# One relu, one sigmoid and one product per item over four shared PSUM banks, with the edges of the bins written by ScalarE

## The chip, the cores and the metric

The kernel runs on one core of a Trainium2 chip. The time is device microseconds of one execution. A core has five engines that run side by side and meet only at semaphores: TensorE (PE, with PEld for its weight loads), VectorE (DVE), ScalarE (ACT), GpSimd (POOL) and SyncE (SP), which here only issues DMAs. PSUM has eight banks of 512 fp32 columns, 128 partitions each; matmuls write there.

## What is computed

```python
def _histc_argmax(x):                       # per image and channel
    flat = x.reshape(B * C, H * W)
    in_range = (flat >= 0.0) & (flat <= 255.0)
    idx = jnp.clip((flat * (NUM_BINS / 255.0)).astype(jnp.int32), 0, NUM_BINS - 1)
    hist = jnp.zeros((B * C, NUM_BINS)).at[rows, idx].add(in_range.astype(jnp.float32))
    return hist.argmax(axis=-1).reshape(B, C)

dominant = _histc_argmax(x)                 # x: (16, 64, 256, 256) fp32
att = (jnp.floor(x).astype(jnp.int32) != dominant[:, :, None, None]).astype(x.dtype)
a = einsum('bchw,oc->bohw', att, conv1_w) + conv1_b
a = relu(bn1(a))
a = einsum('bchw,oc->bohw', a, conv2_w) + conv2_b
return x * sigmoid(bn2(a))
```

There are 16 images of 64 channels and 65536 pixels. For each channel the fullest of 256 bins is found; the pixels outside it give a 0/1 map, which goes through two 1x1 convolutions (64 to 64 channels, 64 to 1) and scales x.

## The kernel before

**Two passes over x.** x is read twice. The first pass builds a histogram of every channel as matmuls of one-hot codes, the second computes the output with the bins that the first has found. An image has 16 items in either pass (ITEMS). An item of the first pass is four channels (128x2048 values), an item of the second is 2048 columns of both halves of the image for all 64 channels (128x2048, one half in partitions 0 to 63 and one in 64 to 127). There are 256 items in each pass.

**One pipeline of steps.** Everything is one software pipeline. Step t works on item t - lag of each stage: load for the first pass (lag 0), its preparation (2), one-hot codes (3), histogram matmuls (4), the rest of the histogram (5), totals (6), load for the second pass (20), halves (21), convolutions (22), output (23). Each engine runs its own list of such steps in its own order, four steps to a loop body (two on TensorE), and waits on semaphores for the others. So steps 0 to 21 have no convolution, steps 23 to 259 have all of it (237 steps), and from step 260 on only the second pass is left for the last 16 to 18 items, of which the 16 of image 16 need the bins of that image, decided at step 261. This last part is called the tail here.

**Second pass of an item.** ScalarE writes `halves` (L295: twice x plus `edge`, the bin's bound, as int16), VectorE turns it into the 0/1 map `att` (`attention`, L416). The convolutions are done in two halves s = 0, 1 of 1024 columns. For each: TensorE `conv1(s)` makes 12 matmuls (three bf16 parts of the weights) into the two banks `pre`, ScalarE `relu(s)` (L283) writes `hidden`, TensorE `conv2(s)` makes 4 fp32 matmuls (8 in the trace) into the two banks `logit`, ScalarE `sigmoid(s)` (L275) writes `gate`, VectorE `product(s)` (L411) multiplies x by it in place, and SP stores 2 x 256 KB. The half s = 0 is finished in the step of the convolutions, the half s = 1 has its `conv2`, `sigmoid` and `product` in the next step. `pre` and `logit` hold one half each, so `conv1` waits for the relu before it and `conv2` for the sigmoid before it.

**First pass beside it, in each step.** VectorE: twelve one-hot instructions (`high_words`, `low_words`, L393), `low` and `quanta` (L465, L467), the shift `high` (L478), `parts` (L495). ScalarE: `evict(1)` of the previous item, `quanta`, `high` mask, `evict(0)`, `parts`, `low` (L303, L313, L324, L338, L341). TensorE: two halves of 128 matmuls (L520) and `select` (L532).

**Once per image** (the second step of a quad, `j == 1`): `decision` on VectorE (L418 to L439) waits for the totals, reduces them to the bins `kbin` and writes them four times as `edge` (four instructions of 32x1, L438), which `halves` on ScalarE waits for. In the main loop it stands under `dve.If`.

**The queue of SP** is in order. In each step: the load for the second pass (it waits until the item four before has been stored, since there are four x2 buffers), the load for the first pass (it waits for ScalarE's `quanta` and `high`), then the stores.

## Time and profile before

| | |
|---|---|
| Time, median of 3 runs | 3441.65 us (3437.14 to 3444.62) |
| Time of the profiled execution | 3447.56 us |
| Its span, first to last instruction | 3445.7 us |
| VectorE busy | 3288.2 us, 95% |
| ScalarE busy | 3225.2 us, 94% |
| TensorE busy | 3090.7 us, 90% |
| DMA moved | 806.43 MB, mean 234 GB/s |
| Longest shares of the chain that ended last | VectorE 69%, issue 19%, TensorE 8% |

The shares are means over the whole span. They have to be read by stretch: the start without convolutions, the long middle, and the tail.

### The profile page before, as it was taken

Reading aid. Unit: us, or ns where it says so; the run is one execution under the profiler, and the core shown is the slowest. Engines: PE = TensorE matmul, PEld = TensorE weight load, DVE = VectorE, ACT = ScalarE, POOL = GpSimd, SP = SyncE. Lnnn points to the kernel's source line nnn. Section 1 sums busy time; section 2 is a strip of 40 time slices with the busy share of each in tenths; the row PEclk is TensorE's granted clock in tenths of the full one; section 3 lists DMA queues with packets and bytes.
Section 4 is the critical chain, followed back from the end, with each engine's and each line's share of the span. In section 5 each row is a group of like instructions: output and inputs, shape, how many; then the busy total and the mean of one; then the engine's idle time right before and its main releaser. Section 6 shows DMA issues by size and latency. Waiting matters only on the chain.

```text
span 3445.7 us, 186070 instructions
## 1 busy us (share of the span) xinstructions
PE 3090.7 (90%) x80896; PEld 2415.4 (70%) x80896; DVE 3288.2 (95%) x5051; ACT 3225.2 (94%) x2818; POOL 0.9 (0%) x5
## 2 busy tenths in 40 slices
PE   5889899999999999899999999999899999999975
PEld 5877777777777777777777777777677777777731
DVE  8989999999999999999999999999999999999943
ACT  6679999999999999999999999999999999999976
POOL 0000000000000000000000000000000000000000
PEclk9999999999999999999999999999999999999988
DMA  3268888888888888888888888888888888888888
GB/s 128 99 175 235 243 242 248 241 250 236 248 249 234 253 229 250 247 244 248 236 251 234 254 247 232 254 237 248 244 242 248 238 248 231 255 247 237 225 224 231
DMA packets 258951, 806.43 MB, mean 234 GB/s; under 512 B 29281, under 2 KB 29409, under 8 KB 226145
## 3 DMA queue, kind: packets, MB, share of 16 engines
q1 hardware_dynamic: 258048, 805.42, 81.4%
q10 hardware_dynamic: 864, 0.50, 0.0%
q8 instruction: 24, 0.39, 0.0%
q14 instruction: 15, 0.11, 0.0%
HBM read 537.37 MB, written 268.44 MB: 234 GB/s over the span
## 4 chain that ended last, share of the span: by engine, by line
DVE 69%; issue 19%; PE 8%; DMA 2%; ACT 1%; SPq 0%; DVEq 0%; ACTq 0%; POOLq 0%
DVE onehot_h L393 28%; DVE onehot_l L393 15%; DVE x L411 9%; PE counts L520 5%; DVE high L478 4%; DVE low L465 4%; DVE quanta L467 4%; DVE att L416 2%; DMA out_y<-x 2%; PE pre L561 2%; PE logit L576 1%; ACT gate L275 1%; DVE parts L495 0%; DVE best L425 0%; DVE sums L421 0%
## 5 line engine op out<-in xcount | busy, mean ns | idle before, releaser
L520 PEld LDWEIGHTS counts<-onehot_l,onehot_h 128*128 128x128 fp8e5 x65536 | 1960.8, 98 | 214.9 <-issue 207.9
L520 PE MATMUL counts<-onehot_l,onehot_h 128*128 128x64 fp8e5 x65536 | 2021.5, 194 | 45.9 <-DVE onehot_l L393 32.8
L393 DVE TENSOR_SCALAR onehot_h<-high 128x2048 uint16<-128x2048 uint16 x2048 | 1293.2, 683 | 10.0 <-PE counts L520 9.9
L411 DVE TENSOR_TENSOR x<-x,gate 128x1024 f32<-128x1024 f32 x512 | 622.8, 1216 | 91.3 <-ACT gate L275 91.3
L561 PE MATMUL pre<-att,w_part 64*64 64x512 bf16 x6144 | 452.4, 397 | 281.9 <-DVE att L416 228.9
L393 DVE TENSOR_SCALAR onehot_l<-low 128x2048 uint16<-128x2048 uint16 x1024 | 656.8, 683 | 0.0
L283 ACT ACTIVATE hidden<-pre,norm 128x1024 f32<-128x1024 f32 x512 | 586.7, 1146 | 59.3 <-PE pre L561 59.2
L275 ACT ACTIVATE gate<-logit,norm 128x1024 f32<-128x1024 f32 x512 | 587.5, 1148 | 17.1 <-PE logit L576 17.0
L576 PE MATMUL logit<-hidden,w 64*64 64x512 f32 x4096 | 562.1, 618 | 5.6 <-issue 3.8
L295 ACT ACTIVATE att<-x,edge 128x2048 int16<-128x2048 f32 x256 | 519.1, 2028 | 20.8 <-DMA x<-in_x 18.1
L341 ACT ACTIVATE low<-low 128x2048 uint16<-128x2048 bf16 x256 | 496.7, 1940 | 7.7 <-DVE low L465 7.7
L324 ACT ACTIVATE high<-x 128x2048 uint16<-128x2048 f32 x256 | 502.2, 1962 | 0.4 <-DVE onehot_l L393 0.4
L313 ACT ACTIVATE quanta<-x 128x2048 int16<-128x2048 f32 x256 | 499.3, 1950 | 2.9 <-DVE high L478 1.8
L561 PEld LDWEIGHTS pre<-att,w_part 64*64 64x64 bf16 x6144 | 154.6, 108 | 399.6 <-issue 343.8
L303 ACT ACTIVATE raw<-counts 128x512 f32<-128x512 f32 x512 | 320.4, 626 | 101.7 <-PE counts L520 101.7
L478 DVE TENSOR_TENSOR high<-high,quanta 128x2048 uint16<-128x2048 uint16 x256 | 311.0, 1215 | 0.1
L532 PEld LDWEIGHTS diag<-raw,sel 128*32 128x32 f32 x4096 | 99.7, 108 | 195.2 <-ACT raw L303 108.0
L576 PEld LDWEIGHTS logit<-hidden,w 64*64 64x64 f32 x4096 | 163.6, 138 | 96.5 <-issue 27.3
L416 DVE TENSOR_SCALAR att<-att 128x2048 bf16<-128x2048 uint16 x256 | 175.1, 684 | 32.0 <-ACT att L295 32.0
L465 DVE TENSOR_SCALAR low<-quanta 128x2048 uint16<-128x2048 uint16 x256 | 175.1, 684 | 0.5
L467 DVE TENSOR_SCALAR quanta<-quanta 128x2048 uint16<-128x2048 uint16 x256 | 174.9, 683 | 0.0
L532 PE MATMUL diag<-raw,sel 128*32 128x128 f32 x4096 | 170.7, 282 | 0.0
(34 smaller groups left out, 300.3 us busy)
## 6 DMA issues: line engine op xcount, KB each, us to landing
x<-in_x SPq DMA_DIRECT2D x256, 1024.0 KB, 5.6
x<-in_x SPq DMA_DIRECT2D x512, 512.0 KB, 6.3
out_y<-x SPq DMA_DIRECT2D x1024, 256.0 KB, 4.1
keys<-in_keys ACTq DMA_DIRECT2D x1, 256.0 KB, 7.2
sel<-in_sel ACTq DMA_DIRECT2D x1, 128.0 KB, 7.1
w_rest<-in_w1t ACTq DMA_DIRECT2D x1, 32.0 KB, 2.4
w<-in_w ACTq DMA_DIRECT2D x1, 32.0 KB, 5.5
x<-in_gather ACTq DMA_DIRECT2D x1, 32.0 KB, 7.1
```

The source lines that it names most:

```text
L275: A.activation(gate[s][:, :], logit[:, :], ACT.Sigmoid, bias=norm[:, 1:2]).then_inc(s_gate, 1)
L283: A.activation(hidden[s][:, :], pre[:, :], ACT.Relu, bias=norm[:, 0:1]).then_inc(s_hidden, 1)
L295: A.activation(att[(j - L_HALVES) % 2][:, :].bitcast(i16), x2[k][:, :], ACT.Identity, scale=2.0, bias=edge[:, 0:1]).then_inc(s_halves, 1)
L313: A.activation(quanta[:, :], src, ACT.Copy, scale=128.0 * bin_scale, bias=-0.5)\
L324: A.activation(high[b][:, :], src, ACT.Sign, scale=-1.0, bias=255.0 + 2.0 ** -16)\
L341: A.activation(low[b][:, :], low[b][:, :].bitcast(bf16), ACT.Copy, scale=2.0 ** 111)\
L393: return V.tensor_scalar(dst, src.rearrange("p (t u) -> p t u", u=U), abs(by), mask, op, ALU.bitwise_and)
L411: V.tensor_tensor(cols, cols, gate[s][:, :], ALU.mult).then_inc(s_product, 1)
L478: V.tensor_tensor(high[bp][:, :], high[bp][:, :], quanta[:, :].bitcast(u16), ALU.logical_shift_left).then_inc(s_high, 1)
L520: last = T.matmul(counts[h][:, WN * g:WN * (g + 1)], oh[:, WM * at:WM * (at + 1)], ol[:, WN * at:WN * (at + 1)], start=t % PACK == 0, stop ...
L561: last = T.matmul(pre[C * k:C * (k + 1), 512 * side:512 * (side + 1)], w_part[n][rows, :], att[b][rows, SUB * s + 512 * k:SUB * s + 512 * ...
L576: last = T.matmul(logit[C * side:C * (side + 1), 512 * k:512 * (k + 1)], w2[rows, :], hidden[s][rows, 512 * side:512 * (side + 1)], start= ...
```

## The change

- The banks `pre` and `logit` (two each) become one tensor `conv` of four banks. `conv1` fills all four (24 matmuls), one `relu` of 2048 columns reads them, `conv2` overwrites them (8 matmuls, 16 in the trace), one `sigmoid` of 2048 columns reads them. `hidden` and `gate` have one buffer of 2048 columns each in place of two of 1024.
- Since the banks are shared, `conv1` waits for the sigmoid of the item before. `conv2` waits for the relu only. `sigmoid` waits for the product of the item before, whose `gate` it overwrites.
- The whole product of an item is one VectorE instruction in the next step (`L_OUT`), and its store is 2 x 512 KB in place of 4 x 256 KB.
- ScalarE writes `edge` itself (`edges`, four activations of 32x1), ahead of `halves`, in the main loop under `act.If`. `decision` on VectorE ends with `kbin`.
- ScalarE's `sigmoid` stands behind `halves`.

```diff
-        pre = pb("pre", [P, SUB], fp32)
-        logit = pb("logit", [P, SUB], fp32)
+        conv_bank = pb("conv", [P, COLS], fp32)
...
-                    def relu(s):
+                    def sigmoid():
                         e = oc.count(j, L_CONV)
-                        act.wait_ge(s_conv1, e * 2 + (s + 1))
+                        act.wait_ge(s_conv2, e + 1)
                         if oc.at_least(j, L_CONV, 1):
-                            act.wait_ge(s_conv2, e * 2 + (s - 1))
-                        A.activation(hidden[s][:, :], pre[:, :], ACT.Relu,
-                                     bias=norm[:, 0:1]).then_inc(s_hidden, 1)
+                            act.wait_ge(s_product, e)
+                        A.activation(gate[:, :], conv_bank[:, :], ACT.Sigmoid, bias=norm[:, 1:2]).then_inc(s_gate, 1)
+
+                    def relu():
+                        act.wait_ge(s_conv1, oc.count(j, L_CONV) + 1)
+                        A.activation(hidden[:, :], conv_bank[:, :], ACT.Relu, bias=norm[:, 0:1]).then_inc(s_hidden, 1)
+
+                    def edges():
+                        act.wait_ge(s_kbin, oc.image)
+                        for q in range(P // R):
+                            A.activation(edge[R * q:R * (q + 1), :], kbin[:, q % 2:q % 2 + 1], ACT.Copy,
+                                         scale=-2.0, bias=-0.5).then_inc(s_edge, 1)
...
-                    def product(s, lag):
-                        e, k = oc.count(j, lag), buf2(j, lag)
-                        dve.wait_ge(s_gate, e * 2 + (s + 1))
-                        cols = x2[k][:, SUB * s:SUB * (s + 1)]
-                        V.tensor_tensor(cols, cols, gate[s][:, :], ALU.mult).then_inc(s_product, 1)
+                    def product():
+                        e, k = oc.count(j, L_OUT), buf2(j, L_OUT)
+                        dve.wait_ge(s_gate, e + 1)
+                        V.tensor_tensor(x2[k][:, :], x2[k][:, :], gate[:, :], ALU.mult).then_inc(s_product, 1)
...
-                        dve.wait_ge(s_kbin, oc.image)
-                        if oc.rep > QUADS + 1:
-                            dve.wait_ge(s_halves, oc.before * ITEMS)
-                        for q in range(P // R):
-                            V.tensor_scalar(edge[R * q:R * (q + 1), :], kbin[:, q % 2:q % 2 + 1], -2.0, -0.5,
-                                            ALU.mult, ALU.add).then_inc(s_edge, 1)
...
-                    def conv1(s):
+                    def conv1():
                         e, b = oc.count(j, L_CONV), (j - L_CONV) % 2
-                        if s == 0:
-                            pe.wait_ge(s_att, e + 1)
-                        if s == 1 or oc.at_least(j, L_CONV, 1):
-                            pe.wait_ge(s_hidden, e * 2 + s)
+                        pe.wait_ge(s_att, e + 1)
+                        if oc.at_least(j, L_CONV, 1):
+                            pe.wait_ge(s_gate, e)
...
-                    def conv2(s, lag):
-                        e = oc.count(j, lag)
-                        pe.wait_ge(s_hidden, e * 2 + (s + 1))
-                        if s == 1 or oc.at_least(j, lag, 1):
-                            pe.wait_ge(s_gate, e * 2 + s)
+                    def conv2():
+                        pe.wait_ge(s_hidden, oc.count(j, L_CONV) + 1)
```

TensorE, one step of the middle with the totals in it. Before:

```order
L561 MATMUL pre<-att,w_part 64x512 x12
L576 MATMUL logit<-hidden,w 64x512 x4
L546 MATMUL totals<-parts,gather 32x64 x8
L520 MATMUL counts<-onehot_l,onehot_h 128x64 x128
L561 MATMUL pre<-att,w_part 64x512 x12
L576 MATMUL logit<-hidden,w 64x512 x4
L532 MATMUL diag<-raw,sel 32x128 x8
L520 MATMUL counts<-onehot_l,onehot_h 128x64 x128
```

TensorE, the same step now:

```order
L558 MATMUL conv<-att,w_part 64x512 x24
L542 MATMUL totals<-parts,gather 32x64 x8
L516 MATMUL counts<-onehot_l,onehot_h 128x64 x128
L571 MATMUL conv<-hidden,w 64x512 x8
L528 MATMUL diag<-raw,sel 32x128 x8
L516 MATMUL counts<-onehot_l,onehot_h 128x64 x128
```

All of `conv1` stands ahead of the first histogram half and all of `conv2` behind it.

VectorE, one step of the middle. Before:

```order
L393 TENSOR_SCALAR onehot_h<-high 128x256x8 x4
L465 TENSOR_SCALAR low<-quanta 128x2048
L467 TENSOR_SCALAR quanta<-quanta 128x2048
L393 TENSOR_SCALAR onehot_h<-high 128x256x8 x2
L411 TENSOR_TENSOR x_3<-x_3,gate 128x1024
L393 TENSOR_SCALAR onehot_h<-high 128x256x8 x2
L478 TENSOR_TENSOR high<-high,quanta 128x2048
L411 TENSOR_TENSOR x_0<-x_0,gate 128x1024
L393 TENSOR_SCALAR onehot_l<-low 128x256x8 x2
L416 TENSOR_SCALAR att<-att 128x2048
L393 TENSOR_SCALAR onehot_l<-low 128x256x8 x2
```

VectorE, such a step now:

```order
L396 TENSOR_SCALAR onehot_h<-high 128x256x8 x4
L463 TENSOR_SCALAR low<-quanta 128x2048
L465 TENSOR_SCALAR quanta<-quanta 128x2048
L396 TENSOR_SCALAR onehot_h<-high 128x256x8 x2
L413 TENSOR_TENSOR x_2<-x_2,gate 128x2048
L396 TENSOR_SCALAR onehot_h<-high 128x256x8 x2
L476 TENSOR_TENSOR high<-high,quanta 128x2048
L396 TENSOR_SCALAR onehot_l<-low 128x256x8 x2
L418 TENSOR_SCALAR att<-att 128x2048
L396 TENSOR_SCALAR onehot_l<-low 128x256x8 x2
```

The product of the item's first half, which stood behind `high` and took a gate of the same step, is gone from there; the one product takes the gate of the step before.

ScalarE at the end of the program, the last item with `halves` and the one before it, with the semaphores each waits for. Before:

```order
L283 ACTIVATE hidden<-pre,norm 128x1024 [waits conv2_done,conv1_done]
L275 ACTIVATE gate<-logit,norm 128x1024 [waits product_ready,conv2_done]
L295 ACTIVATE att<-x_3,edge 128x2048 [waits conv1_done,x2_in3]
L283 ACTIVATE hidden<-pre,norm 128x1024 [waits conv2_done,conv1_done]
L275 ACTIVATE gate<-logit,norm 128x1024 [waits product_ready,conv2_done]
```

ScalarE, the same place now:

```order
L276 ACTIVATE hidden<-conv,norm 128x2048 [waits conv1_done]
L293 ACTIVATE att<-x_3,edge 128x2048 [waits conv1_done,x2_in3]
L272 ACTIVATE gate<-conv,norm 128x2048 [waits product_ready,conv2_done]
L276 ACTIVATE hidden<-conv,norm 128x2048 [waits conv1_done]
L272 ACTIVATE gate<-conv,norm 128x2048 [waits product_ready,conv2_done]
```

Between the relu and the sigmoid of an item there now stands the `halves` of the next.

## Rows read from the trace of the kernel before

**Rows 1.** Windows: us, busy us by engine (instructions), granted clock, DMA share, GB/s.

```profile
500.00:3200.00 2700.00, 2494.87 (x66157) 1961.78 (x66150) 2678.73 (x4106) 2626.67 (x2302) 0.00 (x0) 0.99 0.85 244
3301.00:3441.00 140.00, 83.16 (x648) 26.09 (x648) 53.44 (x51) 102.65 (x83) 0.00 (x0) 0.80 0.85 237
```

**Rows 2.** Waits from 500 to 3200 us: total us, times, longest us.

```profile
DVE x L411 <- ACT gate L275: 15.4, 13, 1.8
```

**Rows 3.** Timeline of a step of the middle: start, us, instruction, idle before it.

```profile
1499.86 0.84 PE L561 MATMUL pre<-att,w_part 64*64 64x512 bf16 x12 [1.03 <-DVE att L416]
...
1500.51 1.05 PE L576 MATMUL logit<-hidden,w 64*64 64x512 f32 x8
...
1500.94 2.49 DVE L393 TENSOR_SCALAR onehot_h<-high 128x2048 uint16<-128x2048 uint16 x4
...
1505.75 1.22 DVE L411 TENSOR_TENSOR x<-x,gate 128x1024 f32<-128x1024 f32 x1
...
1506.89 1.29 DVE L393 TENSOR_SCALAR onehot_h<-high 128x2048 uint16<-128x2048 uint16 x2
...
1509.23 1.22 DVE L411 TENSOR_TENSOR x<-x,gate 128x1024 f32<-128x1024 f32 x1
1510.36 1.29 DVE L393 TENSOR_SCALAR onehot_l<-low 128x2048 uint16<-128x2048 uint16 x2
...
1513.57 2.49 DVE L393 TENSOR_SCALAR onehot_h<-high 128x2048 uint16<-128x2048 uint16 x4
```

**Rows 4.** Timeline around the decision of one image in the middle.

```profile
1656.90 0.16 DVE L432 TENSOR_SCALAR kbin<-kmax 32x2 int32<-32x2 int32 x1
1657.25 0.67 DVE L438 TENSOR_SCALAR edge<-kbin 32x1 f32<-32x1 int32 x4 [0.19 <-DVE kbin L432]
...
1657.95 0.69 DVE L465 TENSOR_SCALAR low<-quanta 128x2048 uint16<-128x2048 uint16 x1
...
1667.10 1.49 PE L561 MATMUL pre<-att,w_part 64*64 64x512 bf16 x12 [3.63 <-DVE att L416]
...
1678.33 1.23 DVE L411 TENSOR_TENSOR x<-x,gate 128x1024 f32<-128x1024 f32 x1 [1.78 <-ACT gate L275]
```

**Rows 5.** Waits from 150 to 500 us.

```profile
DVE x L411 <- ACT gate L275: 7.4, 5, 4.4
```

**Rows 6.** Groups by line, 500 to 3200 us: busy us, mean ns, idle before.

```profile
L283 ACT ACTIVATE hidden<-pre,norm 128x1024 f32<-128x1024 f32 x419 | 481.6, 1149 | 45.8 <-PE pre L561 45.8
...
L295 ACT ACTIVATE att<-x,edge 128x2048 int16<-128x2048 f32 x210 | 426.4, 2030 | 0.0
...
L421 DVE SCALAR_TENSOR_TENSOR sums<-totals,keys 32x256 f32<-32x256 f32 x26 | 9.6, 404 | 0.0
L425 DVE TENSOR_REDUCE best<-sums 32x32 f32<-32x512 f32 x13 | 8.8, 674 | 0.5
```

**Rows 7.** Timeline of the tail.

```profile
3300.11 0.16 DVE L432 TENSOR_SCALAR kbin<-kmax 32x2 int32<-32x2 int32 x1
...
3351.84 1.23 SPq L230 DMA_DIRECT2D x<-in_x  x2
...
3360.59 1.23 SPq L230 DMA_DIRECT2D x<-in_x  x2
...
3414.28 1.49 PE L561 MATMUL pre<-att,w_part 64*64 64x512 bf16 x12 [3.12 <-ACT hidden L283]
...
3415.53 1.85 PE L576 MATMUL logit<-hidden,w 64*64 64x512 f32 x8
```

**Rows 8.** Windows in the tail, columns as in rows 1.

```profile
3335.20:3342.10 6.90, 5.58 (x40) 2.37 (x40) 2.90 (x3) 4.80 (x6) 0.00 (x0) 0.51 0.94 245
3342.10:3345.50 3.40, 1.24 (x20) 0.32 (x12) 0.94 (x2) 3.40 (x3) 0.00 (x0) 1.00 0.68 208
3345.50:3348.90 3.40, 3.37 (x24) 0.95 (x20) 1.22 (x1) 2.37 (x3) 0.00 (x0) 0.50 1.05 228
```

**Rows 9.** DMA issues of the page: count, KB each, median us to landing.

```profile
out_y<-x SPq DMA_DIRECT2D x1024, 256.0 KB, 4.1
```

More of the change, by code:

```diff
@@ L152, in build @@
         att = [sb(f"att{i}", [P, COLS], bf16) for i in range(2)]
-        hidden = [sb(f"hidden{i}", [P, SUB], fp32) for i in range(2)]
-        gate = [sb(f"gate{i}", [P, SUB], fp32) for i in range(2)]
+        hidden = sb("hidden", [P, COLS], fp32)
+        gate = sb("gate", [P, COLS], fp32)
         keys = sb("keys", [P, R, NL * 4], fp32)
@@ L315, in body @@
                     if conv:
-                        relu(0)
-                    if last:
-                        sigmoid(1, L_OUT)
+                        relu()
+                    if not busy and oc.image is not None and j == L_HALVES % STEPS:
+                        edges()
                     if not busy and oc.exists(j, L_HALVES, n1):
@@ L327, in body @@
                         evict(0, L_HIST)
-                    if conv:
-                        relu(1)
-                        sigmoid(0, L_CONV)
+                    if busy and oc.image is not None and j == L_HALVES % STEPS:
+                        if oc.within is None:
+                            edges()
+                        else:
+                            with act.If(oc.within):
+                                edges()
                     if busy and oc.exists(j, L_HALVES, n1):
                         halves()
+                    if conv:
+                        sigmoid()
                     if late:
@@ L556, in conv1 @@
                         pe.sem_inc(conv_begun, 1)
-                        for n in range(3):
-                            for side in range(2):
-                                rows = slice(C * side, C * (side + 1))
-                                for k in range(2):
-                                    last = T.matmul(pre[C * k:C * (k + 1), 512 * side:512 * (side + 1)],
-                                                    w_part[n][rows, :],
-                                                    att[b][rows, SUB * s + 512 * k:SUB * s + 512 * (k + 1)],
-                                                    start=n == 0, stop=n == 2)
@@ new lines, in conv1 @@
+                        last.then_inc(s_conv1, 1)
+                    def conv2():
+                        pe.wait_ge(s_hidden, oc.count(j, L_CONV) + 1)
+                        pe.sem_inc(conv_begun, 1)
+                        for s in range(2):
+                            for k in range(2):
+                                rows = slice(C * k, C * (k + 1))
+                                at = SUB * s + 512 * k
+                                for side in range(2):
+                                    last = T.matmul(conv_bank[C * side:C * (side + 1), at:at + 512], w2[rows, :],
+                                                    hidden[rows, SUB * s + 512 * side:SUB * s + 512 * (side + 1)],
+                                                    start=True, stop=True)
@@ L578, in conv2 @@
                         last.then_inc(s_conv2, 1)
                     if conv:
-                        conv1(0)
-                    if oc.exists(j, L_OUT, n1):
-                        conv2(1, L_OUT)
+                        conv1()
                     if j == 1 and oc.exists(j, L_TOTALS, n1):
@@ L588, in body @@
                     if conv:
-                        conv1(1)
-                        conv2(0, L_CONV)
+                        conv2()
                     if oc.exists(j, L_LATE, n1):
```

51 lines of the change are left out of this document (23 added, 28 removed).

## The prediction, written before the changed kernel was run

> **What bounds the kernel now.** I first read the windows [rows 1]. In the middle, 500 to 3200 us, VectorE is busy 2678.7 of 2700 us, 99.2%; ScalarE 97%, TensorE 92%. So VectorE sets the pace there, and the other two have little to spare. In the tail, 3301 to 3441 us, VectorE is busy 38% and nothing is saturated: there a chain of dependences and the DMA queue set the pace, and the mean granted TensorE clock is 0.80 where it is 0.99 in the middle. Middle and tail need separate sums.
>
> The timeline of one step [rows 3] shows VectorE without a hole: its step begins at 1500.94 and the next at 1513.57, 12.63 us. A term that shortens VectorE's list is worth its full size 237 times, as long as nothing else becomes late. The waits of the middle [rows 2] show what VectorE does lose: 15.4 us in 13 waits of a product for its gate, about once per image. The timeline around a decision [rows 4] shows why. `decision` makes VectorE's `att` late, TensorE stands idle for 3.63 us and then goes on at the lower of its two clocks (12 matmuls of `conv1` take 1.49 us against 0.84 in rows 3), its histogram half delays the convolution behind it, and one step later the product of the first half waits 1.78 us.
>
> **Product, on VectorE in the middle.** A product of 1024 columns holds the engine 1.14 us (1505.75 to 1506.89) and 1.13 us (1509.23 to 1510.36), 2.27 us per item [rows 3]. For one of 2048 columns I need the price of a column: from 256 to 512 columns the fp32 rows go from 404 to 674 ns [rows 6], 1.055 ns each, so 1024 more cost 1.08 us and the long product 1.14 + 1.08 = 2.22 us. Saved: 0.055 us x 237 = **13 us**. Bounds: nothing at all, if a column is a little dearer; and 1.22 - 1.08 = 0.14 us, the whole part of an instruction [rows 3] that its columns don't explain, x 237 = 33 us. I take 13, since the starts in rows 3 show that neighbours overlap and most of that fixed part is hidden already.
>
> A rule bears on this. The Trainium skill, "VectorE: DVE Perf Modes", in "The TRN2 errata", gives an fp32 two-input operation (N + 151)/0.96 ns, which puts a fixed 157 ns on each. Saved in full that would be 0.157 x 237 = 37 us by the page. Its 1024-column figure, 1.224 us, agrees with the 1.22 us in rows 3, but the starts there lie 1.13 apart, so the trace so far speaks against saving it all.
>
> **Decision, on VectorE in the middle.** `kbin` ends at 1657.06 and `low` starts at 1657.95 [rows 4]: the four `edge` instructions and the wait in front hold VectorE 0.89 us. They leave it, in 15 images: **13 us**. On ScalarE they cost four small activations, which I put at 0.2 us each, 0.8 us, between 0.6 us (VectorE's four, 0.67 [rows 4]) and 1.6 us. They are hidden in the middle. ScalarE reaches them about 5 us into VectorE's step and `kbin` is done 4.5 us into it (2.4 of codes, 2.1 of the decision); behind them wait `halves`, the sigmoid, `parts` and `low`, but `att` is only due some 12.5 us into this longer step. ScalarE also gets room: 1024 columns cost 2030 - 1149 = 881 ns there [rows 6], so four instructions of 1.0 us from start to start become two of 1.9, 0.2 to 0.3 us less per step. The condition around them should cost nothing measurable, as the one on VectorE does: in the decision nothing stands idle but 0.19 us.
>
> **Waits for the gate.** Now a product takes the gate of the step before. The sigmoid ends some 9 to 10 us into VectorE's step, and the product that needs it stands 4.8 us into the next, 12.6 us long: 7 to 8 us of reserve against a delay of 1.8 [rows 2, 4]. The 15.4 us should go. With them go part of the 7.4 us at the start [rows 5], where TensorE is late for another reason and also keeps VectorE waiting at the histogram. TensorE's idle time at a decision stays near 2.8 us (3.63 less 0.89), so its clock will still fall at most decisions, which delays `evict(0)` and through it ScalarE's whole order. I leave 3 us for that and 4 at the start: 15.4 + 7.4 - 7 = **16 us**. Bounds: 8 and 22 us.
>
> **New waits in the middle.** `conv1` waits for the gate of the item before: done 2 us before TensorE is there. `conv2` stands behind the histogram half, 4 us long, and the relu is done before it. The sigmoid waits for the product of the item before, which ends 7.1 us into VectorE's step, just when ScalarE gets there. Behind it on ScalarE are queued `parts`, `low`, `evict(1)`, `quanta`, and VectorE waits for `quanta` 2.4 us into its next step. Around this ring: sigmoid 2.0, `parts` 0.2, `low` 2.0, `evict(1)` 0.5, `quanta` 2.0, then VectorE's `low`, `quanta`, two codes and the product, 0.6 + 0.6 + 1.2 + 2.3, hand-overs 0.3: 11.7 us at most in a step of 12.6. It closes with about 1 us to spare, so it costs nothing. SP's store is one pair behind the later product; the load behind it has a whole step until `halves`. Hidden.
>
> **Tail.** Here the shared banks cost. Before, two halves leapfrog: TensorE works on one while ScalarE works on the other, and the period is that of SP's queue and the DMAs, 3351.84 to 3360.59, 8.75 us [rows 7]. Now an item is strictly `conv1`, relu, `conv2`, sigmoid, and the next `conv1` waits for that sigmoid. At the full clock: `conv1` 0.65 + 0.84 = 1.5 us (rows 3: from 1499.86 to 1500.51, and the last of them), `conv2` about 1.9 (twice 1.05 with overlap), two activations of 2.0 (1149 + 881 ns [rows 6]), four hand-overs of 0.1: 7.8 us. At the half clock: `conv1` 1.25 + 1.49 = 2.7 (3414.28 to 3415.53 [rows 7]), `conv2` 3.7 (twice 1.85), the rest as before: 10.8 us.
>
> Which clock? In three windows [rows 8], at the half clock TensorE was busy 5.58 of 6.9 us and then came back to the full one; with 1.24 us of work in 3.4 it fell again; with 3.37 in 3.4 it came back. In the new chain TensorE stands idle for 2.2 us twice per item, at the half clock it works 2.7 and 3.7 us in a row at most. That is nearer to the stretch that fell than to those that rose, so I take three quarters of the items at the half clock: 0.25 x 7.8 + 0.75 x 10.8 = 10.0 us.
>
> The tail hangs on `kbin` of image 16, which ends at 3300.27 [rows 7], 145.4 us before the end. New: `edge` 0.8, `halves` 2.0, the sigmoid queued behind it 2.1, sixteen items of 10.0, product 2.3, two issues 1.0, landing 4.5 (4.1 for half the size [rows 9]): 172.7 us. `kbin` itself comes some 1.5 us later, since the totals stand behind a `conv1` that now waits for a sigmoid. Together 174.2 - 145.4 = **29 us lost**. Bounds: 9 us at SP's period of 8.75 (14.2 + 140.0 - 145.4), 42 us at 10.8.
>
> **Sum.** -13 - 13 - 16 + 29 = -13 us. Against the profiled execution, 3447.56 us (span 3445.7 and 1.9 around it), that gives 3434.6. This execution lay 5.9 us above the median of the three runs, 3441.65, so I forecast 3428.7, say **3429 us**.
>
> **Rivals.**
> *The clock stays up in the tail.* For it: 3342.1 to 3345.5 began at the full clock, and the pauses of 2.2 us are shorter than the 3.63 in rows 4. Against it: that same stretch fell. SP's period then sets the pace, the tail costs 9 and the sum is -33: 3409 us.
> *An instruction's fixed time is saved in full on VectorE*, as the errata section has it. By the row's own bound, 33 in place of 13: 3409 us. Against it are the starts in rows 3.
> *The ring of product and sigmoid does not close.* The place is ScalarE's wait for the product before, with `quanta` queued behind. It decides from about 1 us beyond my sum. At a step of 12.8 us in place of 12.63 the middle gains nothing from the product and loses 0.17 x 237 = 40 us; with -29 from decisions and gates and +29 in the tail this is 3482 us. For it: ScalarE is 97% busy; against it: it gets shorter lists.
> *Tail wholly at the half clock and no gain from the long product*: -29 + 42, 3455 us.
> *The change doesn't do what it says*: the waits for the gate only move to another engine's wait and the long product costs as two: -13 + 29, 3458 us.
>
> **Chances.** Forecast 55% (own range 3416 to 3442, from the bounds of its terms), clock up 15%, fixed time 5%, ring 8%, tail at half 10%, waits only moved 7%. The range leaves out the ring, and the outer parts of the others: 3402 to 3456. A measurement of this kernel tells about 0.2%, 7 us, from no change. Below 3434.8 lie three quarters of the forecast and the first two rivals, 61%; within 7 us 19%; above 3448.5 20%.
>
> **What would show it.** A step of VectorE 12.58 us long with one product of 2.29 us; no waits of the product for the gate in the middle; after `kbin` the next VectorE instruction at once; 1667.10's wait of TensorE shorter by 0.9 us. In the tail a period near 10 us, TensorE waiting for the gate at `conv1`, a granted clock below the 0.80 of rows 1, and `kbin` to the end near 173 us. I am wrong if the middle has new waits of VectorE for `quanta` or `high`, or if the tail's period lies near 8.

## The result, and the profile after

| | before | changed |
|---|---|---|
| Time, median | 3441.65 us (3437.14 to 3444.62) | 3422.15 us (3421.7 to 3426.31) |
| Profiled execution, its span | 3447.56, 3445.7 us | 3421.81, 3420.0 us |
| `kbin` of image 16 to the end | 145.4 us | 166.8 us |
| Mean period of the 16 items behind it | 8.47 us | 9.41 us |

The ratio is 0.9946, 95% interval [0.9934, 0.9957]: 19.5 us faster, inside the range, 7 us below the forecast. On other chips the same code came out at 0.9966 and at 1.0011. Most of the experiments are about that spread; part of it is explained below, and what differs between the chips stays open.

The stretches, columns as in [rows 1] (the last window is the tail of this kernel, which begins earlier):

```profile
500.00:3200.00 2700.00, 2528.69 (x67168) 1997.01 (x67164) 2696.25 (x3907) 2626.87 (x1967) 0.00 (x0) 0.99 0.82 248
3275.00:3415.00 140.00, 73.71 (x568) 23.45 (x560) 44.11 (x29) 82.17 (x43) 0.00 (x0) 0.72 0.71 206
```

VectorE in the middle is now busy 2696.3 of 2700 us. In the tail everything is less busy than in [rows 1], and the granted clock is 0.72 there in place of 0.80.

VectorE and ScalarE around a decision, columns as in [rows 4]:

```profile
1635.41 0.16 DVE L436 TENSOR_SCALAR kbin<-kmax 32x2 int32<-32x2 int32 x1 [0.18 <-DVE kmax L431]
1635.51 0.69 DVE L463 TENSOR_SCALAR low<-quanta 128x2048 uint16<-128x2048 uint16 x1
1636.30 0.86 ACT L281 ACTIVATE edge<-kbin 32x1 f32<-32x1 int32 x4
1637.20 2.01 ACT L293 ACTIVATE att<-x,edge 128x2048 int16<-128x2048 f32 x1
1637.93 2.29 DVE L413 TENSOR_TENSOR x<-x,gate 128x2048 f32<-128x2048 f32 x1
1640.31 1.97 ACT L272 ACTIVATE gate<-conv,norm 128x2048 f32<-128x2048 f32 x1 [1.10 <-DVE x L413]
1644.61 2.78 PE L558 MATMUL conv<-att,w_part 64*64 64x512 bf16 x24 [2.51 <-DVE att L418]
1650.49 2.29 DVE L413 TENSOR_TENSOR x<-x,gate 128x2048 f32<-128x2048 f32 x1
```

`low` starts 0.10 us after the start of `kbin`; before, it started 1.05 us after it (1656.90 to 1657.95 [rows 4]). ScalarE writes the four `edge` in 0.86 us. TensorE's wait for `att` is 2.51 us (3.63 in [rows 4]) and its clock still falls: the granted clock is 0.57 from 1644 to 1648 us, and the 24 matmuls of `conv1` take 2.78 us in place of the 1.49 of the steps beside. The product one step later, 1650.49, waits for nothing; the 1.78 us of [rows 4] are gone, and from 500 to 3200 us no product waits for its gate any more. The step of a decision is 14.75 us (15.61 before), every other step 12.57 (12.64 before, medians of the starts of `attention` over the whole run). A new wait is ScalarE's, of the sigmoid for the product of the item before: 22.3 us in 59 waits, which reaches nobody. Together `kbin` of image 16 comes 47 us earlier, at 3253.2 instead of 3300.3.

Two periods of the tail, columns as in [rows 7]:

```profile
3306.26 2.29 DVE L413 TENSOR_TENSOR x<-x,gate 128x2048 f32<-128x2048 f32 x1 [2.11 <-ACT gate L272]
3306.32 2.78 PE L558 MATMUL conv<-att,w_part 64*64 64x512 bf16 x24 [2.11 <-ACT gate L272]
3309.15 1.97 ACT L276 ACTIVATE hidden<-conv,norm 128x2048 f32<-128x2048 f32 x1 [2.92 <-PE conv L558]
3310.70 1.22 SPq L229 DMA_DIRECT2D x<-in_x  x2
...
3315.37 2.18 PE L558 MATMUL conv<-att,w_part 64*64 64x512 bf16 x24 [2.17 <-ACT gate L272]
3317.59 1.97 ACT L276 ACTIVATE hidden<-conv,norm 128x2048 f32<-128x2048 f32 x1 [2.36 <-PE conv L558]
3319.46 1.99 ACT L293 ACTIVATE att<-x,edge 128x2048 int16<-128x2048 f32 x1
3319.70 3.69 PE L571 MATMUL conv<-hidden,w 64*64 64x512 f32 x16 [2.15 <-ACT hidden L276]
3320.26 1.23 SPq L229 DMA_DIRECT2D x<-in_x  x2
```

Each `conv1` waits for the sigmoid and each `conv2` for the relu, 2.1 to 2.2 us each, as the prediction had it. But SP's load has nearly the same period (3310.70 to 3320.26, 9.56 us), and that I had not seen coming. In this tail `halves` never waits for x, so here the chain through the banks set the period, with SP right beside it. SP's waits in the middle (columns: us in total, times, longest us), before and then after:

```profile
SPq L236 <- ACT high L324: 821.3, 209, 5.8
SPq L218 <- DVE x L411: 465.2, 304, 3.7
SPq L230 <- DMA out_y<-x: 269.2, 193, 2.3
```

```profile
SPq L229 <- DMA out_y<-x: 1641.8, 213, 9.5
SPq L217 <- DVE x L413: 143.2, 111, 4.1
SPq L235 <- ACT high L322: 65.2, 62, 2.9
```

Before, SP was woken by three different events spread over a step. Now it sleeps mostly on one: the landing of the store that it issued last. Then it issues the 1 MB for the second pass, the 1 MB for the first pass and the next store within 4 us:

```profile
1510.41 1.23 SPq L229 DMA_DIRECT2D x<-in_x  x2
1511.97 0.39 SPq L239 DMA_DIRECT2D x<-in_x  x1
1512.55 1.17 SPq L217 DMA_DIRECT2D out_y<-x  x2
1523.32 1.31 SPq L229 DMA_DIRECT2D x<-in_x  x2
```

The store lands behind those 2 MB, a median of 8.5 us after its issue from 500 to 3200 us (8.2 over the whole run, where it was 4.1 before [rows 9]), and only then the next load can go. I call this the ring: load, load, store, landing of the store, next load. In this step it takes 12.9 us (1510.41 to 1512.55, and on to 1523.32), beside VectorE's mean step of 12.70 (203.2 us per image, 16 steps).

The ring did not close at once on this chip. From 500 to 1200 us the store landed in 6.3 us, and SP still waited once per step for each of the three:

```profile
SPq L229 <- DMA out_y<-x: 329.1, 55, 6.7
SPq L217 <- DVE x L413: 95.5, 55, 4.1
SPq L235 <- ACT high L322: 55.8, 55, 2.9
```

From 1400 to 3200 us it landed in 8.8 us, and SP waited for the product in only 45 of some 142 steps.

### The profile page after: what moved, and what is told of

The parts are those of the page before. It is cut to its first block and busy times, and to the rows that moved or that the text cites. A ratio compares the mean times of both kernels' runs of the same rounds, so it can differ in the third digit from the quotient of the medians.

```text
span 3420.0 us, 181172 instructions
## 1 busy us (share of the span) xinstructions
PE 3090.2 (90%) x80896; PEld 2425.9 (71%) x80896; DVE 3257.1 (95%) x4731; ACT 3171.8 (93%) x2370; POOL 0.9 (0%) x5
## 5 line engine op out<-in xcount | busy, mean ns | idle before, releaser
L413 DVE TENSOR_TENSOR x<-x,gate 128x2048 f32<-128x2048 f32 x256 | 587.4, 2294 | 48.3 <-ACT gate L272 48.3
L558 PE MATMUL conv<-att,w_part 64*64 64x512 bf16 x6144 | 401.5, 392 | 194.2 <-DVE att L418 156.2
L272 ACT ACTIVATE gate<-conv,norm 128x2048 f32<-128x2048 f32 x256 | 503.1, 1965 | 54.7 <-PE conv L571 24.4
L571 PE MATMUL conv<-hidden,w 64*64 64x512 f32 x4096 | 516.8, 621 | 38.4 <-ACT hidden L276 38.4
L276 ACT ACTIVATE hidden<-conv,norm 128x2048 f32<-128x2048 f32 x256 | 505.4, 1974 | 46.9 <-PE conv L558 46.9
L322 ACT ACTIVATE high<-x 128x2048 uint16<-128x2048 f32 x256 | 491.2, 1919 | 0.4 <-DVE onehot_l L396 0.4
L558 PEld LDWEIGHTS conv<-att,w_part 64*64 64x64 bf16 x6144 | 194.3, 108 | 320.3 <-issue 245.9
L301 ACT ACTIVATE raw<-counts 128x512 f32<-128x512 f32 x512 | 307.3, 600 | 119.7 <-PE counts L516 118.8
L571 PEld LDWEIGHTS conv<-hidden,w 64*64 64x64 f32 x4096 | 136.0, 135 | 209.7 <-issue 197.6
```

Of the source, the lines that this page charges most:

```text
L272: A.activation(gate[:, :], conv_bank[:, :], ACT.Sigmoid, bias=norm[:, 1:2]).then_inc(s_gate, 1)
L276: A.activation(hidden[:, :], conv_bank[:, :], ACT.Relu, bias=norm[:, 0:1]).then_inc(s_hidden, 1)
L322: A.activation(high[b][:, :], src, ACT.Sign, scale=-1.0, bias=255.0 + 2.0 ** -16)\
L413: V.tensor_tensor(x2[k][:, :], x2[k][:, :], gate[:, :], ALU.mult).then_inc(s_product, 1)
L558: last = T.matmul(conv_bank[C * k:C * (k + 1), at:at + 512], w_part[n][rows, :], att[b][rows, SUB * s + 512 * k:SUB * s + 512 * (k + 1)], ...
L571: last = T.matmul(conv_bank[C * side:C * (side + 1), at:at + 512], w2[rows, :], hidden[rows, SUB * s + 512 * side:SUB * s + 512 * (side + 1)],
```

## The experiments

All times below are medians, each ratio is against the kernel before on the same chip. The three groups ran on three different chips, called the second, third and fourth here; the chip of the result above is called the first. Each chip was used on one occasion, so a difference between chips may also be one between occasions. Where I compare two variants directly, they shared a chip. Unless said, a variant computes all of the output.

### Second chip: the changed kernel and its parts

**The changed kernel again.**

> The changed kernel once more, as the base for the three kernels of this group, on the same chip. Every theory expects what was measured: 0.9946 of before, 3422 us, kbin of image 16 at about 3254 us and 166 us from there to the end.

Measured: 3448.16 us, 1.0011 [1.0002, 1.002]. Nothing of the gain is left. The tail is the same (168.1 us, period 9.53); the middle is not: `kbin` of image 16 comes at 3280.2 instead of 3253.2. Waits in the middle that the first chip did not have:

```profile
ACT att L293 <- DMA x<-in_x: 82.2, 136, 1.4
...
DVE low L463 <- ACT quanta L311: 16.9, 47, 0.9
```

and SP's own in the same stretch:

```profile
SPq L229 <- DMA out_y<-x: 1856.9, 210, 9.5
```

ScalarE waits for x at `halves`, 136 times, and through ScalarE's queue VectorE waits for `quanta`. The images are 203.1 us apart up to 1027 us and 204.8 to 206.6 after it. The store lands in 9.1 us here, from 500 us on.

**Edges back on VectorE**, the rest as changed.

```diff
-                            with act.If(oc.within):
-                                edges()
...
+                        for q in range(P // R):
+                            V.tensor_scalar(edge[R * q:R * (q + 1), :], kbin[:, q % 2:q % 2 + 1], -2.0, -0.5,
+                                            ALU.mult, ALU.add).then_inc(s_edge, 1)
```

> The changed kernel with the four edge instructions back on VectorE, everything else as changed. If the gain is the sum of separate terms on a saturated VectorE, each of 15 decisions holds it 0.87 us longer and nothing else moves: +13 us over the changed kernel, no new waits for the gate. Rival: the longer idle time of TensorE (3.4 in place of 2.5 us) and its lower clock come back as waits of VectorE as they did before, 1.2 us per image more: +31 us.

Measured: 3446.35 us, 1.001 [0.9999, 1.0021]. The decision step is 15.53 us (14.74 in the changed kernel on this chip) and yet the time is the same; ScalarE's waits for x fall from 82.2 to 23.5 us. So here 0.8 us per image less on VectorE bought nothing: something else set the period.

**The one product split in two instructions**, both in the later step, one store behind them.

```diff
-                        V.tensor_tensor(x2[k][:, :], x2[k][:, :], gate[:, :], ALU.mult).then_inc(s_product, 1)
+                        for h in range(2):
+                            cols = slice(SUB * h, SUB * (h + 1))
+                            ins = V.tensor_tensor(x2[k][:, cols], x2[k][:, cols], gate[:, cols], ALU.mult)
+                        ins.then_inc(s_product, 1)
```

> The changed kernel with the product of an item as two instructions of 1024 columns at the same place. If the long product saves only the part of an instruction that neighbours do not hide, VectorE's step goes from 12.57 to 12.64 us and the time up by 0.07 x 237 = 16 us. If an instruction's fixed time were saved in full it would be 33 to 37 us. If VectorE did not bound the middle: 0.

Measured: 3438.04 us, 0.9989 [0.9979, 1.0]. The step is 12.63 us, so the long instruction does save about 0.07 us against two. But the kernel with the *longer* step is 10 us faster than the changed one beside it. It has no wait of `halves` for x, and its images are 204.2 us apart to the end. A step 0.06 us longer is enough for SP to keep up, as the table at the end of this section shows.

**Eight more matmuls behind each `conv1` and `conv2` in the tail**, into a bank that nothing reads there, so that TensorE does not stand idle.

```diff
+                    def fill():
+                        for _ in range(8):
+                            T.matmul(counts[0][0:C, :], w_part[0][:, :], onehot_h[0][:, 0:512].bitcast(bf16),
+                                     start=True, stop=True)
                     if conv:
                         conv1()
+                        if tail:
+                            fill()
```

> The changed kernel, and in the tail (from step 262) TensorE makes eight extra matmuls of 512 columns behind each conv1 and each conv2, into a histogram bank that nobody reads any more. They add work that the output does not need. If the tail's period of 9.5 us is the strict chain at a clock that is low 56% of the time, the clock stays at its upper level and the period falls to the chain's 7.9 us or to the DMA queue's pace of 8 to 8.7: 15 to 25 us faster than the changed kernel, granted clock above 0.95 from 3260 on. If the period is that of stores and loads, the clock rises and the time stays (0 to -3 us). If the fillers delay conv2: slower by up to 20 us.

Measured: 3444.69 us, 1.0008 [0.9999, 1.0016]. The granted clock from 3275 to 3415 us rises from 0.70 to 0.95, and the period is 9.64 us, beside 9.53 without the filler. In place of TensorE, the loads are late; waits in the tail of this variant, of ScalarE and then of SP:

```profile
ACT att L293 <- DMA x<-in_x: 25.6, 13, 2.4
```

```profile
SPq L229 <- DMA out_y<-x: 104.5, 15, 7.5
```

Two limits lie on top of each other in the tail: the chain of the shared banks at the half clock, and SP's ring.

### Third chip: parts of the change in the kernel before

**Edges on ScalarE alone**, banks, products and stores as before.

> The kernel before with only the edges moved to ScalarE (and their condition). If terms are separate: 15 x 0.87 = 13 us faster than before by VectorE's shorter decision, 3429 us. The waits for the gate (15.4 us) may stay or shrink, as TensorE is idle for 2.8 us in place of 3.6 and its clock falls less surely: down to 3415. Rival: ScalarE, 97% busy here, passes its extra 0.8 us per image on to the gate, and half of the gain is lost.

Measured: 3426.91 us (3425.93 to 3428.42), 0.994 [0.9927, 0.9954], 20.7 us faster. The decision step falls from 15.61 to 14.82 us. Before, images were 205.9 and 207.1 us apart in turn; now 204.8 to 205.1, once 206.3. The gate waits in the middle fall from 15.4 to 8.0 us, the tail is unchanged (146.3 us, period 8.48). 0.79 us in 15 decisions and these 7.4 us are 19 us together. The 20.7 us are as much as the full change gained on the first chip.

**The half products both in the later step**, two instructions and four stores of 256 KB, separate halves of the banks. (The stores move with the products; VectorE's part of the edit is shown.)

```diff
                     if last:
+                        product(0, L_OUT)
                         product(1, L_OUT)
...
-                    if conv:
-                        product(0, L_CONV)
```

> The kernel before with only the product (and the store) of an item's first half moved into the next step, ahead of that of the second half. VectorE does the same work. If the waits for the gate come from the tight distance between sigmoid and product within one step, the 15.4 us in the middle and some of the 7.4 at the start go: 15 to 19 us faster, 3425 us, and the tail stays at 145 us or gets up to 3 longer, since products are later there. Rival: the waits move to another instruction of VectorE, 0.

Measured: 3454.95 us, 1.0022 [1.0013, 1.0031]. The waits of the product for the gate are gone, and `kbin` of image 16 comes at 3284.8, 14 us earlier than in the kernel with the filler below, which is the one before in all but its tail (3298.8). The kernel is still slower: the tail takes 166.7 us at a period of 9.83, though its halves still leapfrog. So a tail as long as that of the changed kernel does not need the shared banks; the late product and its stores are enough. It has another limit, though: here `halves` waits for x in all 16 items of the tail, 36.3 us in total, and in the tail of the first result not once. SP in the middle, and the stores:

```profile
SPq L230 <- DMA out_y<-x: 1535.9, 209, 8.0
```

```profile
out_y<-x SPq DMA_DIRECT2D x1024, 256.0 KB, 8.0
```

The same 256 KB transfers as in [rows 9], in another place of the queue: 8.0 us to landing in place of 4.1.

**The filler in the tail of the kernel before.**

> The kernel before with eight extra matmuls of 512 columns behind conv2 of the second half and behind conv2 of the first half in the tail, into a bank that nobody reads. They add work that the output does not need. If its tail is set by SP's queue and the DMAs at 8.75 us, a higher clock changes it by less than 5 us. If its tail hung on the clock as the changed one's does, it would gain 15 us or more.

Measured: 3447.62 us, 1.0004 [0.9995, 1.0013]. The clock rises to 0.99, the period stays 8.47 us. The tail before did not hang on TensorE's clock, and the filler costs nothing by itself.

**Separate halves of the banks with one product**, store of 2 x 512 KB and edges on ScalarE.

```diff
-        gate = [sb(f"gate{i}", [P, SUB], fp32) for i in range(2)]
+        gate = sb("gate", [P, COLS], fp32)
...
-                        dve.wait_ge(s_gate, e * 2 + (s + 1))
+                        dve.wait_ge(s_gate, e * 2 + 2)
+                        V.tensor_tensor(x2[k][:, :], x2[k][:, :], gate[:, :], ALU.mult).then_inc(s_product, 1)
```

> A mixture: banks, relu and sigmoid in halves as before, so that the two halves leapfrog in the tail, but one gate tensor of 2048 columns, one product of 2048 columns in the next step, one store, and the edges on ScalarE. Gains of the middle as changed (17 + 13 + up to 17), tail as before or up to 5 us longer for the later store: about -42, 3400 us, faster than both. Rival: ScalarE keeps its four instructions (12.4 us of a step of 12.57), the second sigmoid is only 1.5 us ahead of the product, and at each decision the product waits: up to 15 us less gain; if ScalarE became the bound, no gain in the middle at all.

Measured: 3445.14 us, 0.9987 [0.9978, 0.9996], 18 us slower than the kernel beside it with edges on ScalarE alone. The middle gained (`kbin` of image 16 at 3269.6, 29 us before the 3298.8 of the kernel with the filler), and the tail lost it again: 170.7 us, period 9.75. From 500 to 3200 us SP waits 1854.5 us for stores. Taking the shared banks away did not bring the tail back either.

### Fourth chip: opening the ring

If the ring is store landing, load, load, store, then a load that waits for an older store should open it.

**The changed kernel once more, as a base.**

> The changed kernel as it is, a base for the other three kernels beside it on the same chip. Theory (SP's ring): each step SP issues the second-pass load, which waits until the store that it issued at the end of the step before has landed, then the first-pass load, then the next store. This ring takes 12.0 to 12.6 us and competes with VectorE's 12.57 us step, so a store that lands in 8.5 us gives about 0.995 of the kernel before and one that lands in 9.1 us gives 1.001. I expect one of the two, with SP waiting for DMA out_y<-x at the second-pass load for more than 1600 us in all. Rival (the first timing was a fluke, or before differs and not after): a ratio unrelated to the landing time of the store.

Measured: 3433.79 us (3432.58 to 3441.53), 0.9966 [0.9953, 0.9979], between the other two chips. Its profiled execution took 3441.42 us, 8 us above that, so its trace shows one of the slower executions. My expectation named two levels, tied to the landing time; the store lands in 9.0 us here and the ratio is neither of them, so the landing time alone does not give the result. How SP falls behind does more, as the table below shows.

**The second-pass load behind the first-pass load and the store.**

```diff
-                    if oc.exists(j, L_LOAD2, n1):
-                        b = buf2(j, L_LOAD2)
...
                     if oc.exists(j, L_OUT, n1):
                         store(oc, j)
+                    if oc.exists(j, L_LOAD2, n1):
+                        b = buf2(j, L_LOAD2)
...
```

> The changed kernel with one thing moved: in each step SP issues the second-pass load behind the first-pass load and the store, so that it waits for a store that is a whole step older. Same transfers, same sizes, same order on every other engine. Theory (SP's ring costs what was lost between the two chips): the wait of SP for DMA out_y<-x at the load falls from over 1600 us to under 300, ACT att <- DMA x<-in_x disappears, the image period returns to 203.1 to 203.3 us, the tail stays near 166 us with a period of 9.4 us (there the chain conv1, relu, conv2, sigmoid at the half clock is as long as the ring): about 3420 us, 0.993 to 0.995 on any chip, some 20 to 25 us under changed_third if that comes out near 1.001 and under 5 if it comes out at 0.995. Rival A (the DMA rate itself is the limit, 3 MB per step): waits for x<-in_x stay where they are, ratio as changed_third. Rival B (the later load comes too late for halves): ACT att <- DMA x<-in_x grows, slower than changed_third.

Measured: 3449.75 us, 1.0008 [1.0, 1.0017]: 16 us slower than the changed kernel beside it. (Its profiled execution took 3441.26 us, its fastest, so the trace shows the mechanism and not the whole 16 us.) SP's wait for a store is gone from the middle entirely, as the theory asked, and the time did not get better:

```profile
SPq L226 <- ACT high L322: 1170.7, 212, 7.7
SPq L217 <- DVE x L413: 144.5, 157, 3.2
```

```profile
ACT att L293 <- DMA x<-in_x: 94.0, 128, 1.8
```

The waits for x grew from 60.7 us in the changed kernel beside it to 94.0, as rival B has it. One step of SP and of ScalarE shows how:

```profile
1501.11 0.39 SPq L230 DMA_DIRECT2D x<-in_x  x1
1501.91 1.24 SPq L217 DMA_DIRECT2D out_y<-x  x2
1503.39 3.69 SPq L240 DMA_DIRECT2D x<-in_x  x2
1513.00 0.39 SPq L230 DMA_DIRECT2D x<-in_x  x1
```

```profile
1510.80 1.97 ACT L322 ACTIVATE high<-x 128x2048 uint16<-128x2048 f32 x1
1512.60 0.66 ACT L301 ACTIVATE raw<-counts 128x512 f32<-128x512 f32 x1
1514.24 2.00 ACT L293 ACTIVATE att<-x,edge 128x2048 int16<-128x2048 f32 x1 [0.98 <-DMA x<-in_x]
...
1524.08 1.92 ACT L322 ACTIVATE high<-x 128x2048 uint16<-128x2048 f32 x1
```

All three transfers now leave when ScalarE's `high` frees the first-pass buffer. Issuing the last pair takes 3.69 us instead of 1.23, and its data lands 8.4 us after each issue (page median; 6.5 in the changed kernel beside it). From `high` (ready at 1500.6) to `halves` (1514.24) is 13.6 us, from there to the end of a later `high` 11.8: 25.4 us for two steps, 12.7 each. One ring replaced another of nearly the same length. So this run does not show that the old ring cost the time on this chip, since nothing came back when it was opened. Rival A, a limit of the DMA engines themselves, is not settled by it either: they are 79% busy at 246 GB/s in the middle (82% at 246 in the changed kernel beside it), with the same bytes per step. In the tail SP's store ring no longer binds, and there the chain of the shared banks shows itself nearly alone, with 5.5 us of waits for x in all: clock 0.67, period 9.92 us.

**The same with the filler in the tail**, behind each `conv1` and `conv2` as in the edit above (the expectation says ahead of them).

> load_behind_store with eight more matmuls ahead of each conv1 and conv2 in the tail alone, into PSUM banks that nothing reads there, so that TensorE does not stand idle and its clock stays up. Leaves nothing out. filled_tail kept the clock at 0.96 and won nothing, since SP's ring was 9.5 us too. Theory (two limits lay on top of each other in the tail): with the ring open the clock now counts, the tail's period falls to 7.9 to 8.5 us and kbin to the end to 140 to 150 us, 15 to 25 us under load_behind_store, about 3400 us, 0.986 to 0.989. Rival A (the chain at the full clock plus the filler is as long as the chain at half clock): no change against load_behind_store. Rival B (in the tail the DMA rate is the limit, about 2 MB per 8.5 us): a period of 8.5 and no less.

Measured: 3435.66 us, 0.9966 [0.9953, 0.9979], 14 us faster than without the filler, and level with the changed kernel beside it (3433.79); clock 0.96, tail 158.5 us, period 9.11. So with SP's ring out of the way the clock does count, less than I expected. In the tail `halves` now waits for x 14 times, 19.5 us in all, so late loads have a part in the 9.1 us. Whether that is the rate of the DMA engines, nearly rival B, is not shown:

```profile
3275.00:3415.00 140.00, 111.63 (x852) 46.43 (x848) 48.92 (x37) 90.35 (x50) 0.00 (x0) 0.96 0.92 231
```

0.92 of the DMA engines' time is used, at 231 GB/s, but the tail of [rows 1] had 0.85 at 237 and the middle of the changed kernel 0.82 at 248, so more bytes per second do go through.

**Separate halves with one product, load behind the store.**

> halves_and_one_product (the kernel before with its separate halves of relu and sigmoid in pre and logit, but one product of 2048 columns a step later, the 2 x 512 KB store, and edges on ScalarE) with the second-pass load behind the store. Theory (the ring alone took that kernel's gain): SP's wait for out_y falls from 1854 to under 400 us, the tail's period falls from 9.75 to 8.5 and kbin to end from 170.7 to under 150, about 3403 us, 0.986 to 0.99, under both the kernel before and the changed one. Rival (in that kernel the late product itself delays the tail, or the DMAs are slow whatever the order): period above 9.3, ratio within 0.003 of the 0.9987 it had.

Measured: 3457.83 us, 1.003 [1.0018, 1.0042]. Wrong by 55 us, and in sign. The tail is the longest of all, 186.7 us at 10.69, with 49.0 us of ScalarE's waits for x in it (33.1 with the load in its old place, on the third chip). The load leaves only behind a product that itself comes a step later; that this lengthened the way from the product to the next `halves` is my reading, no run shows it by itself.

### What the ring does over time

The table is worked out from the timelines: the mean time from the end of a product to the issue of its store in three windows of 200 us (the lag of SP behind VectorE), the distance between images (from `kbin` to `kbin`) early and late in the middle, and ScalarE's waits for x from 500 to 3200 us. The time of the profiled execution stands beside it.

| kernel, chip | lag from 600 | from 1200 | from 2200 | images, early | late | waits for x | us |
|---|---|---|---|---|---|---|---|
| changed, first | 0.23 | 0.33 | 1.29 | 203.2 | 203.2 | 0 | 3421.81 |
| changed, fourth | 1.98 | 3.38 | 6.92 | 203.3 | 204.7 to 206.1 | 60.7 | 3441.42 |
| changed, second | 2.26 | 7.05 | 7.34 | 203.1 | 205.2 to 206.6 | 82.2 | 3450.08 |
| edges on VectorE, second | 1.34 | 1.44 | 3.85 | 203.9 to 204.8 | 203.9 to 205.5 | 23.5 | 3444.61 |
| two products, second | 1.39 | 2.89 | 1.81 | 204.2 | 204.2 | 0 | 3438.27 |

Until `halves` begins to wait for x, the changed kernel's images are 203.2 us apart, give or take 0.1, on all three chips. On the second and fourth chips the lag grows. On the fourth it goes from 1.98 to 3.38 in 600 us, 47 steps, 0.03 us per step, and faster later; on the second the steepest part, from 3.34 (from 800 us) to 6.08 (from 1000 us), is 0.17 per step. So the ring is a few hundredths to two tenths of a microsecond longer than a mean step of 12.70 us (203.2 / 16). When the lag nears 7 us, `halves` waits for x and the images take 205 to 206 us: near 1000 us on the second chip, near 1600 on the fourth, not at all on the first. With a mean step of 12.74 us (edges on VectorE) the lag grows more slowly, and with 12.76 (two products) it stays bounded. That SP falls behind on two chips, and that the waits for x and the longer images begin when it is some 7 us behind, is shown by these lags. That the ring is the cause of the loss is argued from them and from the two products; the run that opened the ring did not bring the time back. Why an image then takes 205 to 206 us, more than the 204.2 at which two products ran without a wait, stays open, and so does what differs between the chips. One difference can be read: with the ring closed (1400 to 3200 us) the store landed in a median of 8.8 us on the first chip, 9.2 on the second and 9.1 on the fourth. That is 0.3 to 0.4 us, more than the 0.03 to 0.17 us by which SP fell behind per step; whether it is the reason is not shown.

## Why the prediction was right or wrong

The time lies inside the range and 7 us below the forecast. By steps:

- **Product, 13 us.** 0.07 us per step instead of 0.055, x 237 = 17 us. The instruction takes 2.29 us and the next starts 2.20 us after it, against 2.27 for two. The Trainium skill, "VectorE: DVE Perf Modes", "The TRN2 errata", gives (2048 + 151)/0.96 = 2.29 us for it, and the trace agrees on that duration (mean 2295 ns). Of the 0.157 us of fixed time that this rule has per instruction, 0.07 was saved, because neighbours overlap. The rival that saves all of it was wrong.
- **Decision, 13 us.** 15.61 - 14.75 = 0.86 us x 15 = 13 us. The edge activations cost 0.86 us for four, hidden, as was said. The kernel before with this part alone confirms it and more: 20.7 us, of which 7.4 are waits for the gate that went with it. So this part and the next overlap.
- **Gate waits, 16 us.** All of the 22.8 us of the product's waits went; what the path gained beyond the two terms above is 47.1 - 16.6 - 12.9 = 17.6 us. That is a remainder and not a measurement of this term; the later product alone brought 14 us on the third chip. The three terms with the later `kbin` had put `kbin` of image 16 at 40.5 us earlier; it came 47.1 earlier. Whether the 1.5 us of delay that I had added were in it can't be read from the remainder.
- **New waits in the middle, nothing.** For the ring of product and sigmoid this held: 22.3 us of waits on ScalarE that reach nobody. **The step that failed is the sentence on SP: "SP's store is one pair behind the later product; the load behind it has a whole step until `halves`. Hidden."** I counted which instruction precedes which and not how long a transfer takes behind others on the same queue. The store's landing in the middle went from 3.9 to 8.5 us and more, the load waits for it, and the ring that this closes is as long as the step. On the first chip it cost nothing in the middle. On the second `kbin` of image 16 came 27 us later than there (3280.2 - 3253.2), on the fourth 17 (3270.5 - 3253.2), and there the sign by which I had called myself wrong did appear: VectorE waits for `quanta`, 16.9 us on the second chip and 10.8 on the fourth.
- **Tail, 29 us lost.** 21.4 lost in the traces. The term was mis-sized: a period of 9.41 us, not 10.0, while the rest of the list came to 166.8 - 16 x 9.41 = 16.2 us instead of 12.7, 1.2 of that in the last issue and landing (6.7 instead of 5.5). The chain exists as described, its clock fell to 0.72, and on the first chip it set the period, since `halves` never waited for x. But it was only half of the mechanism, as a second limit lies right beside it: a tail with leapfrogging halves and late products has 9.83, and the changed kernel with its clock at 0.95 has 9.64, both with waits for x. The rival "the clock stays up" was priced at SP's old period, 8.75; the filled tails show that it would have bought far less with SP's new ring, and 9.11 us at best with the ring open. Where that ring is open, the chain nearly alone gives 9.92 us, beside my 10.0.
- **The sum.** -16.6 - 12.9 - 17.6 + 21.4 = -25.7 us between the two profiled executions, where I had -13. The medians differ by 19.5, because the profiled execution before lay 5.9 above its median.

So the sign of the first result came from terms that the traces bear out, of which the tail was 8 us too dear. One wait that I had declared hidden was at the edge of showing, and on two of the three chips new waits did show. That the first result came from the chip where they did not is luck: at the 0.9966 and 1.0011 of the others, the forecast of 13 us would have had about its size once and the wrong sign once.

## What to carry to other kernels

When work on a queue moves, draw the ring through the DMAs and price it with the landing time *behind what else that queue then issues together*, not with the landing time of the trace before. Here a wait on the transfer issued last bunched everything behind it. If such a ring comes out about as long as the step (here within 0.2 us of 12.70), the gain is not safe: SP fell behind by 0.03 to 0.17 us per step, and from 1000 or 1600 us on the images took 1.5 to 3.4 us longer. And run the parts of a change alone: here one small part, the edges on ScalarE in the kernel before, gave 0.994, as much as the whole change on its best chip (0.9946); the two did not share a chip, so which is faster is not shown. Stores on a queue of their own would be the next thing to try; that was not tried.

## What the runs showed of the hardware that was not expected

- A 256 KB store took a median of 4.1 us to land in one order of the queue and 8.0 us in another (half products both later), with the same bytes per step and the DMA engines 82% busy at 244 GB/s in the middle (85% at 244 in [rows 1]). The 1 MB load went from 5.6 to 8.2 us. So it was the bunching and not the total that made them long.
- Issuing a pair of 512 KB loads took SP 1.23 us when the queue was short, and 3.7 to 4.6 us right behind another 2 MB.
- One code ran at 0.9946, 0.9966 and 1.0011 of the kernel before on three chips, while each interval was 0.002 to 0.003 wide. Before itself moved far less, 3441.65 to 3447.63 us. That this comes of a kernel on the edge of two limits is my reading; no run changed the chip or the occasion alone.
- A TensorE clock of 0.95 to 0.99 in the tail instead of 0.67 to 0.80 was worth nothing in two kernels out of three, and 14 us in the one whose load did not wait for the last store.
